# Moving one of seven weighed inputs of a state space chunk from VectorE to GpSimd

### What is the reference?

```python
xh = silu(x_raw).reshape(B, T, H, R, P)             # H = 32 heads, R = 2, P = 8: 512 columns
xg = (lam * dt)[..., None, None] * xh
xb = ((1.0 - lam) * dt * alpha)[..., None, None] * x_prev
cum = cumsum(log_dA within a chunk of 128)
dmat = exp(where(mask, cum_l - cum_m, -inf))
y_intra = einsum(sg, dmat, xg) + einsum(sb, dmat, xb)
st = einsum(exp(cum_end - cum), Bg, xg) + einsum(exp(cum_end - cum), Bb, xb)
S = cdec * S + st                                    # from chunk to chunk
y_inter = SCALE * einsum(Cc, exp(cum), Sprev)
y = rms((y_intra + y_inter) * silu(z)) @ W_out
```

### What was edited?

`K_X` is the number of weighed inputs of a chunk and `K_V` the number that VectorE makes; GpSimd makes the rest. `K_V` goes from 5 to 4. VectorE's instruction then writes 128 x 2048 elements instead of 128 x 2560, and GpSimd's 128 x 1536 instead of 128 x 1024. Positions, waits and buffers stay.

```diff
@@ -991,7 +991,7 @@
     NT, H, N, R, PD = BATCH_TILES, 32, 64, 2, 8
     DI = H * PD
     XR = DI * R
-    K_X, K_V, SLOTS, RAW = 7, 5, 12, 288
+    K_X, K_V, SLOTS, RAW = 7, 4, 12, 288
     SCALE = float((N * R) ** -0.5)
```

### Where does the old version spend its time?

One profiled execution on the slowest core, in us unless ns is written; L12 is line 12 of the kernel. 1 busy time (PEld: TensorE's weight loads), 2 busy tenths in 40 slices (PEclk: granted clock), 3 DMA queues, 4 the chain that ended last, 5 costly groups with the idle time before them and its releaser, 6 DMA issues. The chain is left out here.

```text
span 1511.4 us, 32936 instructions
## 1 busy us (share of the span) xinstructions
PE 1149.5 (76%) x11392; PEld 740.0 (49%) x11392; DVE 1162.2 (77%) x2675; ACT 774.5 (51%) x1394; POOL 641.3 (42%) x803
## 2 busy tenths in 40 slices
PE   4159992568789689699555999256988898998894
PEld 4039981334545445455253998153443443443433
DVE  7969992398798898899676999467877777777653
ACT  3428871624524424421121887115877676778882
POOL 0536635366476566555202763632531442521100
PEclk9999995879789789899755999566998998999996
DMA  7005442000000000000150334100000000000000
GB/s 229 14 20 154 138 76 72 15 15 2 12 15 5 12 15 6 1 2 2 32 178 18 91 92 75 32 14 1 16 22 1 15 18 13 15 8 8 2 15 8
DMA packets 57443, 55.84 MB, mean 37 GB/s; under 512 B 11354, under 2 KB 46084, under 8 KB 57284
## 3 DMA queue, kind: packets, MB, share of 16 engines
q1 hardware_dynamic: 48196, 35.10, 7.7%
q0 software_dynamic: 9088, 18.63, 5.3%
HBM read 32.97 MB, written 20.73 MB: 36 GB/s over the span
## 5 line engine op out<-in xcount | busy, mean ns | idle before, releaser
L2005 ACT ACTIVATE l_probs<-l_ps 128x1024 f32<-128x1024 f32 (+1 forms) x320 | 288.0, 947 | 106.3 <-PE l_ps L1891 104.3
L722 POOL DMA_INDIRECT ffn_yg<-y_rows,ffn_index x156 | 156.1, 1001 | 165.3 <-POOLq L482 97.0
L1910 PE MATMUL l_ps<-l_probs,l_vs 128*32 128x512 f32 (+3 forms) x1536 | 164.9, 518 | 29.8 <-DVE l_oTs L2238 15.9
L805 ACT ACTIVATE ffn_hT<-ffn_ps_h,experts_b1T,experts_scales 128x256 f32<-128x256 f32 x312 | 150.7, 562 | 26.8 <-PE ffn_ps_h L752 26.4
L267 POOL DMA_INDIRECT combine_og<-o_rows,combine_place x128 | 136.8, 1069 | 53.0 <-issue 33.4
L2229 DVE TENSOR_TENSOR l_probs<-l_probs,last_tri 128x256 f32<-128x256 f32 x256 | 102.0, 436 | 39.2 <-ACT l_probs L2005 37.5
L1204 PE MATMUL ssm_ps<-ssm_X,ssm_near 32*32 32x256 f32 x2048 | 125.9, 394 | 1.6 <-DVE ssm_Y L1618 1.6
L1891 PE MATMUL l_ps<-l_qkT 32*128 32x512 f16 (+3 forms) x768 | 110.0, 338 | 17.8 <-ACT l_probs L2005 15.8
L830 DVE SCALAR_TENSOR_TENSOR ffn_h<-ffn_hT,experts_scales,ffn_h 128x512 f16<-128x512 f32 x156 | 117.2, 751 | 5.6
L768 PE MATMUL ffn_ps_o<-experts_w,ffn_h 128*128 x624 | 112.8, 220 | 2.2 <-DVE ffn_h L830 2.1
L770 PE MATMUL ffn_ps_o<-experts_w,ffn_h 128*128 x624 | 110.9, 220 | 0.0
(11 more groups left out here) (329 smaller groups left out, 2942.6 us busy)
## 6 DMA issues: line engine op xcount, KB each, us to landing
o_rows<-ffn_out_sb SPq DMA_DIRECT2D x78, 128.0 KB, 1.9
y_rows<-ffn_y SPq DMA_DIRECT2D x8, 512.0 KB, 3.0
kept_w<-experts_w SPq DMA_DIRECT2D x16, 256.0 KB
experts_w<-kept_w SPq DMA_DIRECT2D x16, 256.0 KB, 5.1
ffn_yg<-y_rows,ffn_index POOLq DMA_INDIRECT x156
x_res<-in_L_attn_x SPq DMA_DIRECT2D x4, 512.0 KB, 6.1
prep_raw<-in_L_ffn_W SPq DMA_DIRECT2D x1, 2048.0 KB, 10.7
prep_raw<-in_L_ffn_W SPq DMA_DIRECT2D x8, 256.0 KB, 6.5
```

The source lines that it names most:

```text
L722: g_.indirect_dma_start(yg[:, i % RING, j].rearrange("p n d -> p (n d)"), None, w.y_rows.ap(), bass.IndirectOffsetOnAxis(ap=index[:, n:n + ...
L805: s.activation(hT[:, i % 2, c, :], ps_h[:, i % 2, c, :], ACT.Gelu, bias=w.b1T[:, bass.ds(e * HC + c, 1)], scale=SC[:, 6:7]).then_inc(h_rea ...
L1910: ins = t_.matmul(ps_o[VP * h:VP * h + VP, q0 % H:q0 % H + width], vs[:, s % 2, kb, h, :], probs[:, n % PSLOTS, i, at:at + width], start=( ...
L2005: s_.activation(probs[:, w % PSLOTS, i:i + n, 0:width], ps_s[w % 2][:, i:i + n, 0:width], ACT.Exp, scale=SCALE / (UNIT * UNIT)).then_inc(S ...
```

### How fast was the old version?

| | before |
|---|---|
| median of 3 runs | 1514.47 us (1513.38 to 1514.57) |
| the profiled execution's own time | 1513.2 us |
| its span in the trace | 1511.4 us |
| VectorE (DVE) busy | 1162.2 us, 77% |
| TensorE (PE) busy | 1149.5 us, 76% |
| ScalarE (ACT) busy | 774.5 us, 51% |
| GpSimd (POOL) busy | 641.3 us, 42% |
| granted TensorE clock, mean | 0.875 |

### Did it help?

The edit hardly moved the run time (+0.24%).

The changed kernel takes 1516.3 us in the median of 29 executions, the kernel before 1513.1 us on the same chips; the ratio is 1.0024 with a 95% interval of 1.0013 to 1.0034. It is slower by 0.24%, some 3 us. The single executions that were profiled lie only 0.9 us apart; what the change did is read from their state space stretch.

What follows compares the result with a forecast made beforehand. No engine was taken to bind the state space stretch alone: TensorE led many chunks, VectorE batch starts. Collisions (+8 us) and gains (-7 us), partly passed on, gave about +1 us on 1514.5 us: 1515.5 us, range 1507 to 1523 us.

Steps and rivals of the forecast that it cites:

- The forecast of 1515.5 us, no change beyond 0.2%: Whole kernel: 1515.5 us, range 1507 to 1523 us; chances 0.26 faster, 0.39 the same, 0.35 slower.
- the sum: Whole kernel: VectorE's stream near zero, only partly passed on, giving about +1 us on 1514.5 us.
- VectorE's multiply saves 0.56 us a chunk and GpSimd's costs 0.97 us: Each chunk's multiplies: VectorE's falls from 2.82 to 2.25 us, GpSimd's grows from 1.95 to 2.92 us.
- a held product of the state ends 0.4 us later in each chunk: VectorE's state multiply: ends 0.4 us later in chunks that collide with GpSimd's multiply, 0.56 us earlier in others.
- the two engines' collisions would eat the saving: VectorE's stream: some 20 colliding chunks cost +8 us, 12 others gain 7 us, leaving it near zero.
- TensorE's ordered stream sets the pace: State space stretch: TensorE leads many chunks, VectorE those round batch starts; only VectorE's part passes its change on.
- The other side: VectorE's PSUM-reading work fits into GpSimd's longer multiply, keeping most of 18 us; two thirds passed on: 1503 us; faster 0.26.
- The rival that GpSimd's results would come too late for TensorE: Experiments' theory B, state space stretch: TensorE leads, VectorE's saving is worth nothing, later GpSimd results cause the loss; no chance given.

### Why the prediction came out as it did

The main cause of the measured +3.2 us (+0.24%, interval 0.13 to 0.34%): VectorE's instructions with both inputs in SBUF hardly advance while GpSimd multiplies. GpSimd's multiply became 0.88 us longer, VectorE's 0.53 us shorter. Over the kernel VectorE lost 17.1 us of work and gained 17.5 us of being held, so its busy time stayed at 1162 us. The price was not spread evenly. In the last of the four batches every steady chunk (the 27th to the 31st of 32) has one held instruction, the state's product, and VectorE has only 0.21 us of idle time to hide it in; each grew from 9.96 to 10.30 us, 1.7 us in sum. The last batch cost 2.4 us of the 2.7 us by which the stretch of the state space chunks grew in the trace. With the longer GpSimd instruction alone, its additional result unused and VectorE's work kept whole, VectorE was 20.5 us busier and the kernel took 1527.1 us, 0.82% more than before. With the shorter VectorE instruction alone it took 1504.4 us, 0.56% less.

**The forecast of 1515.5 us, no change beyond 0.2%.** The median is 1516.3 us, inside the range of 1507 to 1523 us. The sign was right. The size was three times what was forecast: +3.2 us where the sum gave +1 us, and 0.24% is a little over the bound of 0.2%. That the two times lie within 0.8 us of each other is partly luck, since the forecast started from a median of 1514.5 us for the kernel before, and over 29 executions it is 1513.1 us.

**That VectorE's multiply saves 0.56 us a chunk and GpSimd's costs 0.97 us.** They measured 0.53 and 0.88 us. Scaling a whole duration by its columns overstates both, since part of each instruction doesn't depend on columns: the 512 columns cost 1.04 ns each on VectorE and 1.71 ns each on GpSimd.

**That a held product of the state ends 0.4 us later in each chunk.** Right in mechanism and nearly in size: 0.34 us in the steady chunk.

**That the two engines' collisions would eat the saving, leaving VectorE's stream near zero.** Right: +0.1 us over the kernel. The count behind it was wrong, and that the sum still came out is luck. The forecast had some 20 chunks in which the state's product is held, with 0.97 us more in each, 19 us. It read this off the mean of 0.95 us, but that is a mean of held products (1.0 to 1.8 us) and free ones (0.41 us): in the trace before, 12 of 24 were held, after, 10, and this product gives only 4.9 of the 17.5 us. The rest are instructions that the forecast put at nothing: the additions of the gathered experts' rows (+4.8 us), the product and the reduction for the angles (+2.6 us each), the sums of the outputs (+1.7 us) and the weights (+0.9 us). The 14 us too many on the one were made up by the 12.6 us left out on the others.

**That for many chunks TensorE's ordered stream sets the pace, and only the part of the stretch that VectorE leads passes its work on.** Right that only a part is passed on; the chunks in which TensorE leads are fewer than it said. With VectorE's shorter multiply alone, VectorE's stream lost 20.5 us in the stretch (17.1 us of the multiply and 3.4 us of holds that became shorter with it), the stretch became 13.8 us shorter, and VectorE's waits for TensorE in it grew by 6.9 us. So about two thirds were passed on. In the steady chunks, and in most others, VectorE led; the period didn't move at all in 4 of 31. Shares of 85% busy for TensorE and 88% for VectorE looked like a tie, and they didn't tell this.

**The other side, 1503 us if VectorE could keep its saving.** It kept none. But with nothing added on GpSimd the kernel took 1504.4 us, so the size of what was at stake, two thirds of the saving, had been read rightly. Its condition, that VectorE's PSUM-reading work falls into GpSimd's longer multiply, is met by one instruction of the steady chunk, the 0.41 us scaling of the score block; the state's product comes right behind it and is held.

The rival that GpSimd's results would come too late for TensorE has no support: TensorE's wait for GpSimd in the stretch was 3.8 us before and 3.7 after, and in the steady chunks, where the loss is, VectorE is idle for 0.21 us of 10 in both kernels and waits there for neither engine.

The Trainium skill, "GPSIMD Engine Reference", section "Key points", says that GpSimd shares its SBUF interfaces with VectorE and that instructions in a two-port mode or with two SBUF inputs contend. The trace agrees for two SBUF inputs: the state's product took 0.41 us alone and 2.69 us when it began 0.40 us into GpSimd's multiply. The trace also shows that an instruction with one of its two operands in PSUM keeps its 0.41 us there. No run here was made for two-port modes.

### What carries over to other kernels?

Work moved from VectorE to GpSimd isn't free because GpSimd is idle: count the VectorE instructions that read two SBUF operands and fall into GpSimd's long one, for here each ended only when that one had. A busy engine whose busy time does not fall when its work is cut is being held up; look for groups whose mean grew though their shapes did not. Before splitting a multiply differently, see whether what runs beside the other engine's long instruction can take a form with a PSUM operand. Here that was worth 0.5% with the split left alone, in a run that replaced the state's decay of each head by a constant; a form that keeps the decay was not run.

### What did the runs show of the hardware?

The hold goes both ways and lasts to the end of the other's instruction. GpSimd's 256-column product takes 0.72 us at its shortest, and 2.71 us when issued 0.16 us into VectorE's multiply of 2.28 us, ending 0.59 us after it. The state's product on VectorE, 0.41 us alone, ended 0.28 us after GpSimd's multiply whatever was left of that one: it took 1.81 us behind a multiply of 1.93 us and 2.69 us behind one of 2.81 us. So most of its work came after the hold. In one place of both traces two GpSimd instructions stood back to back, and an addition of the experts' rows (0.33 us at its shortest) that began in the first was held through both: 2.58 us before, 3.46 us after. What is held counts as busy in the profile, so VectorE's 88% in the stretch is not all work.

The instruction need not be a plain product: the additions of the experts' rows and the reduction of the angle, of the form scalar-tensor-tensor with both tensors in SBUF, were held too (the latter 1.58 us before and 2.45 us after).
